# A shift transposed into another PSUM bank and ahead of the values' product, with reciprocals one slot later

### What does this kernel compute?

```python
d = H // n                                   # H = 256, n = 16
Q = relu(queries @ Wq + bq); K = relu(keys @ Wk + bk); V = relu(values @ Wv + bv)
Q_, K_, V_ = (a.reshape(Bb, S, n, d).transpose(2, 0, 1, 3) for a in (Q, K, V))
key_masks = sign(abs(sum(K, axis=-1)))
scores = einsum('hbqd,hbkd->hbqk', Q_, K_) / d ** 0.5
scores = where(key_masks[None, :, None, :] == 0.0, NEG, scores)
scores = where(tril[None, None] == 0.0, NEG, scores)
out = einsum('hbqk,hbkd->hbqd', softmax(scores), V_).transpose(1, 2, 0, 3).reshape(Bb, S, H)
out = queries + relu(out @ Wo + bo)
out = (out - out.mean(-1)) / (std(out, ddof=1) + EPS)
```

### Which lines change?

The transposed shift is written to `qk_bank` instead of `misc_bank`. TensorE transposes ahead of the values' product instead of behind it, and waits there for the read of `qk_bank`; the projection of the next slot waits for the shift's copy. VectorE copies the shift in the same slot, behind the residual sum and ahead of the row statistics, instead of at the start of the next slot. The reciprocals move from the end of the slot with r = 1 into the slot with r = 2, behind the second part (the last group's stay), and their store goes behind the four transfers of the numerators. The waits on `misc_bank` follow.

```diff
-        shift_t = misc_bank[:].bitcast(BF16)[0:2 * NH, 0:P]
+        shift_t = qk_bank[:].bitcast(BF16)[0:2 * NH, 0:P]
 ...
# SyncE, slot
-                g = (n - 14) // G
-                if r == 2 and s.has(g, NG):
-                    wait(sp, recip_done, s.groups(g + 1), True)
-                    sp.dma_start(recip_dram[g % 2].rearrange("(p t) -> p t", p=P), recip[:]).then_inc(recip_out, 16)
 ...
                 if r == 2 and s.has(g, NG - 2):
                     numerators(s, g)
+                if r == 2 and s.has(g, NG):
+                    wait(sp, recip_done, s.groups(g + 1), True)
+                    sp.dma_start(recip_dram[g % 2].rearrange("(p t) -> p t", p=P), recip[:]).then_inc(recip_out, 16)
 ...
# TensorE, project_qk
                 wait(pe, qk_evac, s.seqs(n))
+                if s.has(n - LB - 1, NB):
+                    wait(pe, shift_done, s.seqs(n - LB))
 ...
# TensorE, transpose_shift
                 wait(pe, parts_done, s.seqs(b + 1))
-                if s.has(s.n - LW, NB):
-                    wait(pe, z_done, s.seqs(s.n - LW + 1))
-                elif s.n % G == 1 and s.has((s.n - 5) // G, NG):
-                    wait(pe, key_bias_done, s.at(2 * ((s.n - 5) // G + 1), 4))
+                if s.has(s.n, NB):
+                    wait(pe, qk_evac, s.seqs(s.n + 1))
 ...
# TensorE, key_sums
-                if s.has(s.n - LB - 1, NB):
-                    wait(pe, shift_done, s.seqs(s.n - LB))
+                if s.has(s.n - 1 - LW, NB):
+                    wait(pe, z_done, s.seqs(s.n - LW))
 ...
# TensorE, project_out
-                if s.has(s.n - LB - 1, NB):
-                    wait(pe, shift_done, s.seqs(s.n - LB))
-                elif s.has(b - 1, NB):
+                if s.has(b - 1, NB):
                     wait(pe, z_done, s.seqs(b))
 ...
# TensorE, slot
                             project_v(s)
+                        if s.has(n - LB, NB):
+                            transpose_shift(s)
                         if s.has(n - LC, NB):
                             for c in range(NC):
                                 weighted_v(s, n - LC, c)
-                        if s.has(n - LB, NB):
-                            transpose_shift(s)
 ...
# VectorE, shift_rows
-                b = s.n - LB - 1
+                b = s.n - LB
 ...
# VectorE, slot
-                if shifted:
-                    shift_rows(s)
 ...
                     second_part(s)
+                if r == 2 and s.has((n - 14) // G, NG - 1):
+                    reciprocals(s, (n - 14) // G)
                 if scored:
                     row_max(s, 2)
                     row_max(s, 3)
                     shift_of(s)
                 if s.has(n - LW, NB):
                     residual(s)
-                if r == 1 and s.has((n - 13) // G, NG):
-                    reciprocals(s, (n - 13) // G)
+                if scored:
+                    shift_rows(s)
+                if s.has(n - LW, NB):
+                    statistics(s)
+                if r == 1 and (n - 13) // G == NG - 1:
+                    reciprocals(s, NG - 1)
```

More of the change, by code:

```diff
@@ L788, in residual, with statistics @@
                                          ALU.max, ALU.add).then_inc(z_done, 1)
+            def statistics(s):
+                b = s.n - LW
+                g = b // G
                 wait(dve, z_done, s.seqs(b + 1))
@@ L823, in slot @@
                 n, r = s.n, s.n % G
-                scored, shifted = s.has(n - LB, NB), s.has(n - LB - 1, NB)
-                if shifted:
-                    shift_rows(s)
+                scored = s.has(n - LB, NB)
                 if s.has(n - 1, NB):
```

### What did one profiled run look like?

One profiled execution on the slowest core, in us unless ns is written; L12 is line 12 of the kernel. 1 busy time (PEld: TensorE's weight loads), 2 busy tenths in 40 slices (PEclk: granted clock), 3 DMA queues, 4 the chain that ended last, 5 costly groups with the idle time before them and its releaser, 6 DMA issues.

```text
span 966.4 us, 35030 instructions
## 1 busy us (share of the span) xinstructions
PE 879.6 (91%) x12162; PEld 760.5 (79%) x12162; DVE 706.5 (73%) x1901; ACT 660.6 (68%) x1157; POOL 576.1 (60%) x500
## 2 busy tenths in 40 slices
PE   1679899999999999999999999999999999999862
PEld 1467788788888888888888888888888888888752
DVE  2155577777878887878778788878878788788853
ACT  2236576776767777777778677777777777777662
POOL 5754466566666665666666666665766666665112
PEclk9889999999999999999999999999999999999995
DMA  6866889988988899898888989888888999887652
GB/s 153 188 174 155 203 204 248 223 223 231 229 225 223 237 255 229 245 222 229 230 229 225 251 229 246 228 230 229 231 220 240 250 234 247 214 216 211 165 111 88
DMA packets 143648, 208.31 MB, mean 216 GB/s; under 512 B 25838, under 2 KB 61677, under 8 KB 143598
## 3 DMA queue, kind: packets, MB, share of 16 engines
q1 hardware_dynamic: 143598, 207.64, 84.3%
HBM read 68.19 MB, written 17.83 MB: 89 GB/s over the span
## 4 chain that ended last, share of the span: by engine, by line
PE 51%; DMA 27%; SPq 8%; issue 5%; ACT 3%; DVE 3%; POOL 2%; DVEq 0%; ACTq 0%; POOLq 0%
DMA den<-o_raw 12%; PE qk_bank L468 11%; DMA stack_q<-shift 10%; PE st_bank L517 8%; PE pv_bank L531 8%; PE s_bank L503 7%; PE misc_bank L572 5%; PE v_bank L482 5%; SPq L360 5%; DMA stack_k<-k_part 3%; PE st_bank L520 2%; PE s_bank L506 2%; ACT o_raw L678 1%; PE misc_bank L569 1%; ACT o_hi L670 1%
## 5 line engine op out<-in xcount | busy, mean ns | idle before, releaser
L664 ACT ACTIVATE probs<-st_bank,key_bias 128x512 f32<-128x512 f32 x512 | 325.0, 689 | 233.4 <-PE st_bank L520 233.4
L751 DVE TENSOR_REDUCE row_shift<-s_bank 128x4 f32<-128x512 f32 x512 | 329.2, 684 | 81.0 <-PE s_bank L506 78.0
L517 PE MATMUL st_bank<-stack_q,stack_k 128*128 128x128 bf16 x2048 | 177.3, 221 | 18.9 <-DMA stack_q<-shift 16.3
L517 PEld LDWEIGHTS st_bank<-stack_q,stack_k 128*128 128x128 bf16 x2048 | 128.4, 98 | 75.8 <-issue 44.0
L503 PE MATMUL s_bank<-stack_k,stack_q 126*128 126x128 bf16 x2048 | 176.8, 219 | 10.8 <-DMA stack_k<-k_part 6.3
L503 PEld LDWEIGHTS s_bank<-stack_k,stack_q 126*128 126x128 bf16 x2048 | 141.8, 98 | 15.8 <-issue 9.4
L531 PE MATMUL pv_bank<-probs,v_aug 128*32 128x128 f32 x4096 | 138.9, 276 | 0.2 <-ACT probs L664 0.2
L945 POOL TENSOR_TENSOR rest<-proj,q_part 128x512 f32<-128x512 f32 x64 | 74.3, 1162 | 83.6 <-DVE q_part L739 83.6
L953 POOL TENSOR_TENSOR q_part<-rest,q_part 128x512 bf16<-128x512 f32 x64 | 74.9, 1170 | 82.2 <-DVE q_part L744 82.2
L962 POOL TENSOR_TENSOR o_all<-o_all,recip_all 128x256 f32<-128x256 f32 x128 | 93.7, 735 | 49.2 <-DMA recip_all<-recip_dram 49.1
L945 POOL TENSOR_TENSOR rest<-proj,k_part 128x512 f32<-128x512 f32 x64 | 74.6, 1165 | 80.7 <-DVE k_part L739 80.7
(11 more groups left out here) (93 smaller groups left out, 1948.7 us busy)
## 6 DMA issues: line engine op xcount, KB each, us to landing
stack_q<-q_part SPq DMA_DIRECT2D x192, 256.0 KB, 5.7
stack_k<-k_part SPq DMA_DIRECT2D x192, 256.0 KB, 5.4
xT_raw<-xT SPq DMA_DIRECT2D x32, 512.0 KB, 4.2
cT_raw<-cT SPq DMA_DIRECT2D x32, 512.0 KB, 6.0
x_rows<-x SPq DMA_DIRECT2D x32, 512.0 KB, 5.6
o_all<-o_raw SPq DMA_DIRECT2D x128, 128.0 KB, 4.6
recip_all<-recip_dram SPq DMA_DIRECT2D x128, 128.0 KB, 2.8
out<-z SPq DMA_DIRECT2D x32, 512.0 KB, 3.1
```

Of the source, the lines that this page charges most:

```text
L517: pe.matmul(st_bank[c % 2][:, (h % CH) * P:(h % CH + 1) * P], stack_k[g % 2][:, h, tok(b)], stack_q[g % 2][:, h, tok(b)], start=(h % CH == ...
L664: act.activation(probs[:, c, :], st_bank[c % 2][:], ACT.Exp, bias=key_bias[:, b % RING:b % RING + 1], scale=D ** -0.5).then_inc(exp_done, 1)
L751: dve.tensor_reduce(row_top[:, b % 2, CH * c:CH * c + CH], s_bank[c % 2][:].rearrange("p (h k) -> p h k", k=P), AX.X, ALU.max).then_inc(ma ...
```

### How fast was the old version?

| | |
|---|---|
| time, median of 3 runs | 960.55 us (960.42 to 966.87) |
| the profiled execution's own time | 968.15 us |
| its span | 966.4 us |
| mean granted TensorE clock | 0.975 |
| busy: TensorE, VectorE, ScalarE, GpSimd | 879.6 (91%), 706.5 (73%), 660.6 (68%), 576.1 (60%) us |
| DMA engines' mean share | 84.3% |

### What was predicted before the run?

TensorE, 91% busy, was taken to bound the steady part. From 960.55 us, minus 25 for the wait for the shift, plus 10 for the fourth slot and 3 for ties elsewhere, it forecast 948 us, between 931 and 963.

### Faster or slower?

Run time went up by 1.1%.

The changed kernel takes 974.87 us (median of 9 runs, 969.47 to 980.28) against 963.49 us before (9 runs, 956.94 to 971.68): a ratio of 1.0111, 95% interval 1.0078 to 1.0143. It is slower by 1.1%.

A forecast was written before the change was run, and what follows sets the result against it.

The forecast's parts named there:

- The later reciprocal store should still reach its readers in time: Reciprocals' store behind the numerators, slot with r = 2: claimed to land in time for its readers, with no cost charged.
- The wait for the shift, 25 us, lies on the path and nearly all of it goes: TensorE's gap once per group of four slots: 32 x 0.79 = 25 us on the path, nearly all saved.
- The transfer should start at least 0.8 us earlier, so the wait goes: Shift's copy no longer behind denominators and reciprocal, transposition 1.08 us earlier: shift's transfer starts at least 0.8 us earlier.
- The transposition ahead costs 10 us in the fourth slot and 3 us for ties: Transposition waiting for query/key bank and shift's parts: 0.3 us in one slot per group, 10 us; 3 us elsewhere.
- The prediction's route to a slower kernel: Transposition waits 0.3 us in all 128 slots: 38 us added against 25 saved, about 974 us; chance of slower 0.10.

### Why was the prediction wrong?

The main cause of the loss is the reciprocals' store behind the four transfers of the numerators (512 KB): the broadcast of the reciprocals has to wait for that store, and everything issued behind the broadcast comes late. Times here are counted from the start of the values' product in the slot with r = 1, the second of a group's four, as medians of 24 groups. The store lands at 10.7 us, against 6.0 us when only the transposition was moved. The broadcast waits for that landing at the head of the one queue that issues all transfers (76.2 us in all, 4.5 before) and goes out at 10.8 us instead of 8.3; in the group with the longest wait the DMA engines meanwhile ran dry for 2 us (a share of 0.04, 12 GB/s). What follows the broadcast meets the fills of the stacks: the query stack's fill lands at 28.5 us instead of 26.9, and in the next group the key stack's fill lands at 7.0 us instead of 5.7. The small transfer of the shift, issued right behind that fill, lands at about the same time, 6.6 us instead of 5.7.

TensorE does not wait in every group. Of the changed kernel's 24 steady groups 16 take 27.1 to 27.7 us, much as with the transposition moved alone (27.1 to 27.4 us each); the 8 in which the key stack's fill lands later than 8.0 us take 28.1 to 29.9. In these 96 slots TensorE's idle times over 0.15 us are 5.3 us for the shift, 1.8 for the key stack and 2.1 for the operand of the output projection, which comes after the broadcast; with the transposition moved alone none of the three occurs. The steady 96 slots, timed in the profiled execution from the values' product of sequence 15 to that of 111, show it part by part:

| | whole kernel, median, us | profiled execution, us | its 96 slots, us |
|---|---|---|---|
| before | 963.5 | 968.2 | 659.7 |
| both halves | 974.9 | 974.9 | 669.0 |
| reciprocals and store later, alone | 984.3 | 995.9 | 682.0 |
| transposition moved, alone | 958.9 | 959.9 | 656.7 |
| both halves, store back ahead of the numerators | 961.2 | 965.5 | 656.9 |
| both halves, broadcast without its wait for the store | 959.3 | 957.5 | 656.6 |

The profiled execution of the third row is the slowest of its five, so its 682.0 is high. The last two rows leave VectorE's new order untouched and take away the store's place or the wait for it; each brings the steady slots back to the same 656.6 to 656.9 us, 12 us below the changed kernel. The last row takes away the broadcast's wait alone (it reads other numbers of the same size), and with it the cause is shown; the row above agrees, though it also moves the numerators 2.5 us later. The standing queue is not the cost by itself: with the store back alone it stood 64.5 us for VectorE's reciprocals, and GpSimd still waited for the broadcast in 31 groups. The Trainium skill, "DMA: Bandwidth & Descriptors", in its section "Anatomy of one DMA — SWDGE (gpsimd) path", says that DMA engines do not wait on semaphores and that any such wait happens on the issuing sequencer before dispatch. The section is about transfers that GpSimd issues; this trace agrees for SyncE's, with 58.6 and 17.6 us of waiting on SyncE's queue and an almost empty stretch of the engines behind it.

Point by point:

- "The later reciprocal store should still reach its readers in time": this is the step that failed. The prediction gave no reason and put it at 0 us. The first reader is the broadcast, and what waits with it is the whole queue. The step cost 12.3 us in 96 slots (669.0 - 656.7), 16 us over 128.
- "The wait for the shift, 25 us, lies on the path and nearly all of it goes": right for the transposition alone, where that wait fell from 16.3 to 0.3 us on the matmul side. An undisturbed slot before, that with r = 3, takes 6.59 us, so four with the key sums' 0.20 take about 26.6; before they took 27.5 on average, so some 30 us were there to gain in 32 groups, part of it in waits that the prediction did not count (2.7 us for VectorE's row maxima). That 25 us came near is partly luck: it took the 0.79 us of one group for all 32, while the wait for the shift was 16.3 us in 25 waits. In the changed kernel 8.1 us of this wait stayed.
- "The transfer should start at least 0.8 us earlier, so the wait goes": the start was earlier, but the start is not what sets the landing. With the reciprocals moved alone, the shift was issued 0.9 us earlier and landed 0.2 us later, with a fill that landed 1.2 us later.
- "The transposition ahead costs 10 us in the fourth slot and 3 us for ties": the first term was right, the second too small. In the slot with r = 3 the wait for the bank's read was 0.33 us (from the first matmul of the values' projection to what follows it is 1.26 us to the transposition when that was moved alone, and 0.93 us to the values' product before), 11 us in 32 groups. But every slot loses 0.11 us, 14 us in 128, where I had 3. A transposition of constants added at the same place cost only 0.04 us, and 0.06 behind the product, so the place is not what costs; that it is the waiting is likely, and which wait, or the loss of run-ahead behind it, was not separated.
- The sum of the transposition's half, about 30 us gained and 25 us paid, comes near the 4.6 us that it measured (958.86 against 963.42). The reciprocals' half then adds 16.0 us (974.87 - 958.86). The prediction's route to a slower kernel, a wait of 0.3 us for the transposition in all 128 slots, gave about 974 us; that the kernel took 974.87 us is luck, since that wait did not come in all slots and the loss came from the store.

### What carries over to other kernels?

When one queue issues all transfers, a small store that a later transfer of the same queue waits for should go ahead of the large ones, as it did here at a gain of 13.7 us; look at what the queue itself waits for, not only at whether the reader at the far end is in time. For a transfer that is late, find what was issued ahead of it and when that lands, before moving its start. A change of two parts can hide a gain in one behind a loss in the other: time them apart.

### What was not expected of the hardware?

One more small transposition in each of the loop's eight slots, added ahead of the values' product, made TensorE stand still for 4 to 5 us at the start of 8 of the loop's 12 turns, 37.2 us in all. A turn then has 1648 TensorE instructions in the trace instead of 1632 (the changed kernel has 1633 and no such stop). The kernel before has no packet on the instruction queue between 222 and 829 us, which is nearly the whole loop behind its first turn; with the added transposition there are 103 packets in all instead of 31, nine more for each of the 8 stops, and with it behind the product 85, nine more for each of 6 stops. So it looks as if the loop's instructions, kept until then, had to be loaded again in those turns; why in some turns and not in others stays open. The Trainium skill, "Runtime: NRT & Kernel Launch", in its section "Instruction fetch mechanics", says that a taken branch whose target is not in the fetched window has to wait for a DMA fetch; the stops at the start of a turn and their packets agree with that. A loop that shows such stops can't be probed by adding instructions, except through the slots between the stops.
